# Holding back the loads behind the adjacency until its first quarter has landed

### What does this kernel compute?

```python
# x: (16, 512, 256), adj: (512, 512), all float32
h = maximum(layernorm(x), 0)
x = x + einsum('bnd,do->bno', einsum('nm,bmd->bnd', adj, h), weight) + bias      # layer 0
h = maximum(layernorm(x), 0)
h0 = h
for _ in range(3):                                                               # layer 1, gated
    a = einsum('nm,bmd->bnd', adj, h)
    av = concatenate([a, a], -1)
    z = sigmoid(av @ w3.T + b3 + h @ u3.T + c3)
    r = sigmoid(av @ w4.T + b4 + h @ u3.T + c3)
    hv = tanh(av @ w5.T + b5 + (r * h) @ u5.T + c5)
    h = (1 - z) * h + z * hv
x = x + h
```

### What does the change do?

SyncE's program gets one wait, after the issue of the fourth adjacency tile: it goes on only once the first adjacency tile has landed. The loads behind it keep their order. The semaphore is the one on which ScalarE and TensorE already wait.

```diff
             load_x(0, 1)
             for k in range(T):
                 load_adj(k)
+            sp.wait_ge(adj_loaded[0], 16)
             sp.dma_start(bias_row[:], l0_bias.partition_broadcast(P)).then_inc(bias_row_loaded, 16)
             load_x(1, 0)
             sp.dma_start(w_sum[:, W0], l0_weight).then_inc(w_loaded[W0], 16)
```

### Where does the old version spend its time?

How to read it: one execution, slowest core, us unless ns; L and a number is a source line. 1 busy time by engine, 2 the same in 40 slices (tenths; PEclk the granted TensorE clock), 3 DMA queues, 4 the chain that set the end, 5 groups by cost and what they waited for, 6 DMA issues and landing times.

```text
span 148.2 us, 2561 instructions; the slowest of 8 cores (147.2 to 148.2 us)
## 1 busy us (share of the span) xinstructions
PE 140.1 (95%) x670; PEld 116.6 (79%) x670; DVE 108.0 (73%) x225; ACT 76.0 (51%) x138; POOL 30.2 (20%) x48
## 2 busy tenths in 40 slices
PE   4879999999999999999999999999999999999990
PEld 4746989788876888888888888888888888888980
DVE  0799979979479896886858959179493594464883
ACT  4183336566489533764346734458344393133640
POOL 1139959539100022000400003100013000000000
PEclk9999999999999999999999999999999999999999
DMA  3999300810400003120121100211002111030004
GB/s 102 209 276 331 113 4 0 117 27 2 71 7 0 0 9 88 49 52 18 34 72 53 54 6 17 76 53 53 18 5 72 53 51 35 0 142 7 0 0 142
DMA packets 8990, 8.96 MB, mean 60 GB/s; under 512 B 2064, under 2 KB 6288, under 8 KB 8976
## 3 DMA queue, kind: packets, MB, share of 16 engines
q1 hardware_dynamic: 8032, 7.48, 17.1%
q0 software_dynamic: 944, 1.31, 4.8%
HBM read 4.59 MB, written 1.05 MB: 38 GB/s over the span
## 4 chain that ended last, share of the span: by engine, by line
PE 78%; DVE 7%; DMA 5%; issue 4%; ACT 2%; POOL 1%; DVEq 1%; ACTq 0%; POOLq 0%
PE ps_a L339 22%; PE ps_z L350 6%; PE ps_z L349 6%; PE ps_z L348 6%; PE ps_v L348 6%; PE ps_v L350 6%; PE ps_v L349 6%; PE ps_r L339 4%; PE ps_r L350 3%; PE ps_r L349 3%; PE ps_r L348 3%; DMA w_sum<-gate_weights 3%; PE ps_z L363 2%; DMA xs<-x 2%; PE ps_v L363 2%
## 5 line engine op out<-in xcount | busy, mean ns | idle before, releaser
L319 POOL DMA_DIRECT2D staging<-staging x16 | 8.0, 507 | 66.9 <-DVE staging L774 66.9
L572 ACT ACTIVATE a_hi<-ps_a 128x512 fp32r<-128x512 f32 x14 | 8.2, 597 | 17.5 <-PE ps_a L339 17.5
L339 PE MATMUL ps_a<-adj_hi,nat_hi 128*128 128x512 f32 x56 | 15.7, 393 | 1.1 <-ACT adj_hi L544 1.1
L737 DVE TENSOR_TENSOR a_lo<-ps_a,a_hi 128x512 fp32r<-128x512 f32 x14 | 9.4, 686 | 8.4 <-ACT a_hi L572 8.4
L339 PE MATMUL ps_a<-adj_lo,nat_hi 128*128 128x512 f32 x56 | 15.3, 393 | 0.2 <-DVE adj_lo L674 0.2
L339 PE MATMUL ps_a<-adj_hi,nat_lo 128*128 128x512 f32 x56 | 15.2, 390 | 0.0
L800 DVE TENSOR_TENSOR r<-ps_r,hu 128x512 f32<-128x512 f32 x12 | 8.2, 691 | 9.0 <-PE ps_r L350 9.0
L606 ACT ACTIVATE r<-r,gate_bias 128x512 f32<-128x512 f32 x12 | 8.3, 722 | 11.2 <-DVE r L800 11.2
L339 PEld LDWEIGHTS ps_a<-adj_hi,nat_hi 128*128 128x128 f32 x56 | 10.3, 188 | 3.9 <-issue 1.9
L824 DVE TENSOR_TENSOR v<-v,z 128x512 f32<-128x512 f32 x10 | 6.9, 694 | 8.3 <-ACT v L634 8.3
L339 PEld LDWEIGHTS ps_a<-adj_lo,nat_hi 128*128 128x128 f32 x56 | 10.3, 188 | 2.7 <-issue 0.7
(11 more groups left out here) (109 smaller groups left out, 339.0 us busy)
## 6 DMA issues: line engine op xcount, KB each, us to landing
staging<-staging SPq DMA_DIRECT2D x48, 32.0 KB, 1.9
xs<-x SPq DMA_DIRECT2D x4, 256.0 KB, 5.3
staging<-adj_t SPq DMA_DIRECT2D x4, 256.0 KB, 6.4
outs<-xs SPq DMA_DIRECT2D x32, 32.0 KB, 1.9
w_sum<-gate_weights SPq DMA_DIRECT2D x3, 256.0 KB, 8.2
w_sum<-gate_weights POOLq DMA_DIRECT2D x3, 256.0 KB, 4.5
w_sum<-u_weights SPq DMA_DIRECT2D x2, 256.0 KB, 8.1
staging<-staging POOLq DMA_DIRECT2D x16, 32.0 KB, 1.8
```

Source lines behind the costliest of these rows:

```text
L319: pool.dma_start(landed_square(e, (e + 2) % G), state_square(e, (e + 2) % G)).then_inc(opposite_moved[c], 16)
L339: return pe.matmul(mix_bank[q][j][:], rows[s][:, k, tile(j)], columns[:, k, :], start=start, stop=stop, skip_group_check=True)
L572: act.activation(to, sums, ACT.Copy).then_inc(a_hi_ready, 1)
L737: dve.tensor_tensor(to, sums, high.bitcast(F32), ALU.subtract).then_inc(a_lo_ready, 1)
```

### What were the times without the change?

| what | value |
|---|---|
| time before, median of 3 runs | 151.56 us (149.91 to 168.91) |
| the profiled execution's own time | 149.74 us |
| its span, slowest core (all cores) | 148.2 us (147.2 to 148.2) |
| granted TensorE clock, mean of each core | 0.992 to 1.000 |
| busy: PE, DVE, ACT, POOL | 140.1, 108.0, 76.0, 30.2 us |
| share of PE in the chain that ended last | 78% |
| DMA in the chain that ended last | 5% |
| HBM read, mean rate over the span | 4.59 MB, 38 GB/s with the 1.05 MB written |

### Faster or slower?

New time over old: 1.0134, so slower.

The changed kernel takes 152.44 us (median of 6 runs, 151.8 to 152.72), the kernel before 150.84 us over its 6. Against the kernel before the ratio is 1.0134, with a 95% interval of 1.0091 to 1.0178: about 2 us slower. The medians lie only 1.6 us apart because the ratio leaves out slow runs, and the kernel before had two among its 6 (153.9 and 168.91 us).

What follows compares the result with a forecast made beforehand. The prediction took TensorE's first 20 us as bound by normalize, split, mix, hardly by loads; landings 0 to 1 us later, mostly hidden by slack, cost 0 to 0.5 us at the end: 150.9 us, range 149.6 to 152.8 us.

Steps and rivals of the forecast that it cites:

- An adjacency that lands sooner buys nothing: First 20 us: ScalarE's three later adjacency splits run from 9.31 us without a DMA wait, so earlier landing gains next to nothing.
- SyncE resumes at 6.3 us, 2.4 us late: SyncE's wait ends at about 6.3 us; the bias load, issued at 3.85 us before, and all behind go about 2.4 us later.
- The queues stay fed, so no gap opens and landings slip by 0 to 1 us: DMA queues: 0.6 to 0.7 MB left at 6.4 us keeps engines busy until about 9 us; landings 0 to 1 us later.
- The nearest reader is ScalarE's split of the weights, and its slack of 0.85 us hides most: ScalarE's split of the projection's weights at 12.62 us: 0.85 us idle before the mix's first eviction mostly hides the delay.
- If all landings slip by 2.4 us, 152.3 us: Strongest opposing case: weights' split starts at 15.0 us, first eviction moves from 14.10 to 15.6 us, 1.5 us at the end.

### Why was the prediction wrong?

The prediction said 150.9 us, within 149.6 to 152.8 us, of which the change was to cost 0 to 0.5 us. The 152.44 us lie within that range, but the ratio of 1.0134 (1.0091 to 1.0178) is a clear loss of about 2 us.

**The main cause** is the load of the bias row: one 1 KB row, read 128 times. Behind the wait it goes over the DMA engines nearly alone and slowly, and what is queued behind it lands late. Two runs show it. With the bias alone issued ahead of the wait, and x and the weights behind it (issued 0.2 and 0.3 us earlier than with the change on average), the kernel took 150.46 us, 1.0013 of the kernel before (0.9979 to 1.0047). With the wait and the order of the change kept, and the bias tile filled from 128 different rows of 1 KB (so that the bias isn't what is added), it took 150.36 us, 0.998 (0.9942 to 1.0017). That run changed the place in memory along with the repetition, so which of the two makes the bias load slow is not parted. The later issue of x and the weights is common to both runs and costs nothing that can be measured. The average core says the same: its span is 149.3 us with the change, 148.25 us with the bias ahead of the wait and 148.03 us with distinct rows, where the kernel before, measured beside these two, had 148.16 and 148.00 us.

Point by point:

- *An adjacency that lands sooner buys nothing.* Held: ScalarE's three later adjacency splits take 1.66 us in a row with the change as before.
- *SyncE resumes at 6.3 us, 2.4 us late.* Too early. 6.3 us is when TensorE's turns that wait for the first adjacency quarter began on core 1; on the three other cores of the same profile where they waited for it they began at 7.0, 7.1 and 7.8 us. With the change the bias was issued at 6.4 to 8.5 us, 7.1 us on average, so 3.2 us late. One core's landing had been taken for all, and the time is that of the slowest.
- *The queues stay fed, so no gap opens and landings slip by 0 to 1 us.* This is the step that failed. The loads were issued before the adjacency had drained (on core 1 the bias at 7.20 us, the drain at about 8.4 us), but between 8.4 and 11.6 us core 1 moved 28 to 141 GB/s, where it had moved 230 GB/s or more. The bytes in line were counted, and not how fast the next load in line can go. The split of the projection's weights began at 14.5 us on average instead of 12.7 us: 1.8 us late. The Trainium skill, "DMA: Bandwidth & Descriptors", section "Queues, rings and completion order", says that each DMA engine consumes the descriptors of a ring in order. The trace agrees as far as landings can tell: on core 1 x was issued 0.37 us behind the bias, and the waits on the two ended in this order, 0.58 us apart, at 13.08 and 13.66 us.
- *The nearest reader is ScalarE's split of the weights, and its slack of 0.85 us hides most.* The slack was read rightly, but it is one of three limits. With the weights issued ahead of the wait and the bias and x behind it, the kernel still took 1.0183 of the kernel before (1.0115 to 1.0251): TensorE's second pass of the projection waited for GpSimd, 2.03 us on core 6. With that order on GpSimd mended too, it took 1.019 (1.0156 to 1.0223): the third pass waited up to 2.3 us for VectorE, which runs row 1's statistics first. The prediction had seen that bias and x named no wait, and had not taken the margin of either (on core 1 GpSimd's bias addition began at 11.96 us, before the split at 12.62 us, and the bias had landed at 10.65 us: 1.3 us).
- *If all landings slip by 2.4 us, 152.3 us.* This was named as the way to the slower side, and it is nearly the time that was measured. Core 1 went that way: its weights' split came 2.1 us late, the first eviction of the mix 1.18 us late (15.28 instead of 14.10 us), row 1's mix 1.18 us late (19.29 instead of 18.11 us), and the span grew by 1.1 us (148.2 to 149.3 us), so nothing is given back later. That the sum also meets the time of the slowest core is partly luck: it has one delay for all cores and only the weights' path, while the cores with the longest spans lost time by a clock of 0.50 too, as shown next.

**Why the slowest core loses more than the average one.** The delay differs by core. In the changed kernel's profile core 4 had its bias in 4.3 us, its GpSimd, VectorE and ScalarE did their parts as before, and its span was 147.2 us with the same program. Core 5 got its first adjacency quarter at 8.4 us and its bias at 14.7 us, and took 150.9 us. But the loads behind the wait are not the larger part of that:

```profile
8.54 1.10 PE L485 MATMUL ps_v<-ident 128*128 128x128 f32 x6 [2.04 <-DMA staging<-adj_t]
...
15.39 1.07 PE L340 MATMUL ps_a<-adj_lo,nat_hi 128*128 128x512 f32 x4
```

TensorE had idled 2.04 us for that quarter, which is issued ahead of the wait, and then ran at 0.50 from 10 to 12 us. Its first mix ended at 16.46 us instead of 14.26 us, 2.2 us of the 2.9 us by which the span grew (148.0 to 150.9 us). Nothing shows that the change made this quarter late; with distinct rows in place of the bias another core got it after 9 us, and took 150.1 us. On other cores the TensorE clock adds to the late loads. Changed kernel, core 3, then core 1, in stretches of 2 us (stretch, then PE, PEld, DVE, ACT and POOL busy, granted clock, DMA share, GB/s):

```profile
14.00:16.00 2.00, 0.04 (x1) 0.00 (x0) 1.64 (x8) 1.17 (x3) 0.95 (x2) 1.00 0.99 330
16.00:18.00 2.00, 1.70 (x11) 1.55 (x12) 2.00 (x7) 1.23 (x3) 2.00 (x3) 0.92 0.56 195
18.00:20.00 2.00, 2.00 (x11) 2.00 (x11) 1.89 (x6) 0.01 (x1) 1.67 (x3) 0.50 0.02 5
20.00:22.00 2.00, 2.00 (x11) 1.82 (x10) 1.47 (x4) 1.42 (x3) 0.31 (x1) 0.73 0.00 0
```

```profile
14.00:16.00 2.00, 0.40 (x2) 0.03 (x1) 1.64 (x8) 1.25 (x3) 1.33 (x3) 1.00 0.93 325
16.00:18.00 2.00, 1.90 (x14) 1.73 (x15) 1.89 (x7) 1.14 (x3) 2.00 (x3) 1.00 0.83 290
18.00:20.00 2.00, 2.00 (x17) 1.87 (x16) 1.87 (x5) 0.20 (x1) 1.48 (x2) 1.00 0.10 20
```

Both started the projection at 16.0 to 16.1 us. Core 3 had idled 2.05 us ahead of it, core 1 1.60 us. Core 3 then ran at 0.50 (18 to 20 us), which is 1.2 of 2.4 GHz, and reached row 1's mix at 20.91 us against 19.29 us; its span is 1.0 us longer. How much of the measured 2 us is due to the clock stays open: ten transposes laid into the gap left the time at 1.0138 of the kernel before (1.003 to 1.0246), with one core still at 0.989.

Open, too, is why the same bias load costs nothing when it is issued at 3.85 us, right behind the adjacency. It is no shorter there (6.5 to 7.3 us from issue to landing), but its packets then run among others: on core 1 168 of the 439 packets between 8.4 and 10.8 us were under 2 KB, at a mean of 281 GB/s. Nor is the place right behind the adjacency always safe: with the bias alone ahead of the wait, it took 9.6 us on one core, whose rate sank to 49 GB/s and whose span was 150.3 us.

### What carries over to other kernels?

Before holding a load back, look at what becomes the head of the queue: a small load that reads one row many times can keep the engines slow (here 10 to 50% busy for about 3 us on one core), and all behind it is late, however few its bytes. Here it cost nothing ahead of the wait, so hold back the large loads and not this one. And take the slack of every load behind the wait, on every core, from its landing to its first reader: here ScalarE had 0.85 us and GpSimd 1.3 us, and mending one engine's order only showed the next.

### What did the runs show of the hardware that was not expected?

- A load of 128 x 1 KB from one and the same 1 KB row moved 46 GB/s on core 5 when it was nearly alone (105 packets in 2.4 us, engines 37% busy). The same size and pieces from 128 different rows landed in 2.4 to 5.7 us instead of 4.3 to 6.4 us, with the same order and wait.
- A gap did not always cost the clock: with the weights issued ahead of the wait, gaps of 2.0 and 2.2 us in the weight loads ahead of the second pass (cores 4 and 6) left the clock at 1.00, while gaps of 1.8 to 2.2 us on cores 1, 2 and 7 were followed by 0.50 to 0.65 over the next 2 us or more.
- In one execution of the changed kernel the first adjacency quarter, issued at 1.97 us on every core, landed between 6.3 and 8.4 us from core to core.
